# Two attentions and an MLP on one Trainium2 core: the second attention's heads in pairs on half arrays, maxima over two banks, the Q/K split on GpSimd

## The chip, the cores and the metric

The program runs on one of the eight cores of one Trainium2 chip. Its time is device microseconds of a whole execution, and lower is better. The median of three runs of the kernel before is 1608.34 us (1607.64 to 1608.5).

## What is computed

The reference is a stack of two cross-attention layers over batches of 256 x 512. The first layer (attention, output projection, norm and an MLP) is computed by code that the change does not touch. The second reads the first one's result as `query` and the context as `context`:

```
B, Cq, Lq = query.shape            # 8, 256, 512
H, D = 16, Cq // 16                # 16 heads of 16 channels
q = Wq @ query;  k = Wk @ context;  v = Wv @ context     # per batch
attn = softmax(einsum('bhdi,bhdj->bhij', q, k) * D**-0.5)
out  = einsum('bhij,bhdj->bhdi', attn, v)
return Wo @ out + bo + query
```

Everything is float32. To keep that accuracy with single-pass matmuls, an operand is split into a rounded high part and a low rest, and a product is the sum of three: hi x hi, hi x lo, lo x hi.

## The kernel before

`attention1` takes the 16 heads of a batch in four groups of four heads. One group of one batch is a **unit**: 32 units in all, eight batches of four. A loop body (`Fori`) holds two batches, with a first and a last turn written out apart.

A projection writes q (`Q`) or k (`K`) of two units at once into one PSUM bank. ScalarE rounds it to `srcA` (L1248), VectorE subtracts to get the low part (L1297), GpSimd makes the copy for the third product (L1350), and SyncE then moves each head's rows to `QKS` with three transfers per head (`STACK`, L1132): the three products of a head become one contraction of 3 x 16 rows, which lie at rows 0, 32 and 64, so that the matmul has 96 rows.

A unit then has these steps:

- **S** (L1174): q times k for each head, 16 matmuls of 512 columns. VectorE takes the row maximum of each bank (L1309). S of a unit runs three steps ahead of the unit's own ST.
- **M** (L1184): TensorE turns the maxima into rows, VectorE negates them (L1315), and SyncE writes them as row 96 of `QKS` (L1429). S of the unit must be done before, and the unit's first ST waits for the transfer.
- **ST** (L1200): the transposed scores with the maximum subtracted by that extra row, 16 matmuls of 512 columns into three PSUM banks in turn. ScalarE takes the exponential of each bank into `PT` (L1258). An ST may write its bank when the exponential of three banks before is done.
- **AV** (L1212): four times four heads' `PT` times V; the four heads stand side by side in the array as four tiles of 32 columns. V carries ones, so that the sums come with it. ScalarE copies the result to `O` (L1265), and GpSimd sends the sums through DRAM, has them inverted and spread (`R`, `SC`, L1369), and scales (`OH`, L1378).

`step` writes out the order by hand: eight **stages** per unit, each with one ST (two matmuls) and one S (two matmuls) of a later unit. Between them stand AV (four per unit), M (stage 5), the projections `Q`, `K` (odd units), `V` (four per batch) and `OUT` (two per batch), and `X`, the split of a batch's inputs (ScalarE L1239, GpSimd L1344). All engines walk the same list, so this is also the order of ScalarE's, VectorE's and GpSimd's work. S, Q, K, M, V and OUT share four PSUM banks in turn (`GEN`); `claim` waits until the use four banks before has been released.

Of the kernel before, what the change touches and what calls it, by code (L numbers as in the profile page):

```python
# [12 lines left out]

# [910 lines left out]

def attention1(nc, psum, query, context, w_q, w_k, w_v, w_out, b_out, y_out):
# [20 lines left out]
    HALVES = 2  # L946
    HKT = KT // HALVES
    NST = HALVES * HPG
    PIECES = NST * HKT
    ST_BANKS = 3  # L950
    OPS = 96
    GEN = (3, 4, 5, 6)
    OBANK = 7

    with ExitStack() as ctx:
# [12 lines left out]
        QKS = sb("QKS", [P, RING, HPG, 2 * L], F32R)  # L968
        PT = sb("PT", [P, NST, HKT * L])
        V = sb("V", [P, 2, KT, GROUPS // 2, 2, HPG, ROWS])  # L970
# [7 lines left out]
        srcA = sb("srcA", [P, 2 * L], F32R)  # L978
        srcB = sb("srcB", [P, 2 * L], F32R)
        srcC = sb("srcC", [P, 2 * L], F32R)  # L980
# [3 lines left out]
        mx = sb("mx", [P, KT, HPG])  # L984
# [3 lines left out]
        recips_d = nc.dram_tensor("recips_rows", (2, HPG, L), F32, kind="Internal").ap()  # L988


        stagew = PT[:, 0:3, 0:CT * C].rearrange("p m (t n) -> p m t n", t=CT)
        stageo = PT[:, 3, 0:CT * C].rearrange("p (g n) -> p g n", g=CT)
# [10 lines left out]
        gen_released = sem("gen_released")  # L1003
        x_loaded = sem("x_loaded")
        x_hi = sem("x_hi")
        x_lo = sem("x_lo")
        qk_hi = sem("qk_hi")
        qk_copied = sem("qk_copied")
# [10 lines left out]
        recips_loaded = sem("recips_loaded")  # L1019
        o_scaled = sem("o_scaled")  # L1020
# [6 lines left out]
        STACK = 16 * 3 * HPG  # L1027
        LAPS = TURN // RING

        USES = {"S": 2, "Q": 1, "K": 1, "M": 1, "V": 1, "OUT": 1}  # L1030

        AHEAD = 3
        PROLOGUE = [("XL", 0, 0), ("X", 0, 0), ("X", 0, 1), ("X", 0, 2), ("X", 0, 3), ("Q", 0, 0), ("K", 0, 0), ("STACK", 0, 0), ("STACK", 0, 2)]
        PROLOGUE += [("V", 0, n) for n in range(KT)] + [("XL", 1, 0)]
        PROLOGUE += [("S", 0, i) for i in range(NST)] + [("Q", 1, 0), ("K", 1, 0), ("M", 0, 0)]
        PROLOGUE += [("STACK", 1, 0), ("STACK", 1, 1)] + [("S", 1, i) for i in range(AHEAD)]
        PROLOGUE += [("STACK", 1, 2), ("STACK", 1, 3)]

        def step(lu, first, last):
# [5 lines left out]
            out = []  # L1045
            if lu % 2 == 0 and lu + 3 < units and before:
                out += [("STACK", lu // 2 + 1, 2)]
            out += [("RL", b - 1, 0)] * (g == 0 and not (first and b == 0))
            between = {2: [("V", b + 1, 2), ("V", b + 1, 3)] * more}.get(g, [])
            if lu % 2 == 1:  # L1050
                between = [("Q", (lu + 3) // 2, 0), ("K", (lu + 3) // 2, 0)] * (lu + 3 < units)
            if g == 3 and not (first and b == 0):
                between += [("OUT", b - 1, 0), ("OUT", b - 1, 1)]
            for i in range(NST):
                out += [("ST", lu, i)]
                if i < 2 and before:
                    out += [("AV", lu - 1, i + 2)]
                if i == 5:
                    out += [("AV", lu, 0)] + [("M", lu + 1, 0)] * (lu + 1 < units)
                    if lu % 2 == 1 and lu + 3 < units:  # L1060
                        out += [("STACK", (lu + 3) // 2, 0), ("STACK", (lu + 3) // 2, 1)]
                    if lu % 2 == 0 and lu + 3 < units and before:
                        out += [("STACK", lu // 2 + 1, 3)]
# [4 lines left out]
                if i == 2:  # L1068
                    out += between[0:1]
                    out += [("OC", lu // 2 - 2, 0)] * (lu % 2 == 0 and not (first and lu < 4))  # L1070
                if i == 3:
                    out += between[1:2]
# [430 lines left out]
```

## Time and profile before

| | |
|---|---|
| median of the runs | 1608.34 us |
| span of the profiled execution, first to last instruction | 1606.8 us |
| TensorE busy in the span | 1424.1 us (89%) |
| VectorE, ScalarE, GpSimd busy | 963.4, 664.0, 548.3 us |
| second attention, its first projection to the end | from about 1040 us |

The profiled execution's time outside its span is not shown; the median of the runs lies 1.5 us above its span, and a time below is that of a span plus 1.5 us. In the profile PE is TensorE's matmul, PEld its weight load, DVE VectorE, ACT ScalarE, POOL GpSimd, SPq SyncE's transfers. A timeline row is: start (us), duration (us), engine, line, operation, output<-input, count, and in brackets the idle time before it with what ended it. In a row with a count, the duration runs from the first's start to the last's end.

### The profile page before, as it was taken

To read this page: it belongs to the slowest core of one execution; us is meant where nothing else is said; L and a number is where in the kernel's file an instruction comes from. 1 tells how busy PE (TensorE), PEld (TensorE's weight loads), DVE (VectorE), ACT (ScalarE), POOL (GpSimd) and SP (SyncE) were. 2 spreads that over 40 slices of the span, in tenths; PEclk is the share of its full clock that TensorE was granted. 3 is DMA by queue.
4 is the path that set the end of the run, shared out by engine and by line. 5 is a ranking of instruction groups with operands and counts; after the bars stand their busy time and mean duration, and the time that the engine had idled before them with its cause. 6 is when DMAs were issued, how large, how long until landed. Compare 5 with 4: busy or idle time off the path is not lost. (4 is left out here: it accounts for less than half of the span.)

```text
span 1606.8 us, 23607 instructions
## 1 busy us (share of the span) xinstructions
PE 1424.1 (89%) x7712; PEld 987.0 (61%) x7712; DVE 963.4 (60%) x1494; ACT 664.0 (41%) x1190; POOL 548.3 (34%) x613
## 2 busy tenths in 40 slices
PE   5898988989898873699999999579999999999993
PEld 3676766767676642578888888445555555555542
DVE  5587877778787853432322321357777677776770
ACT  3333333333333320443222322226666666666672
POOL 3233533344353322361101010241634444435444
PEclk9899999999999976799999999769999999999997
DMA  5433334333343311521002010253343434533321
GB/s 182 103 102 87 101 102 110 104 87 90 93 107 87 90 40 55 174 79 67 12 1 79 0 53 0 79 93 67 81 104 77 110 82 86 118 79 86 63 63 52
DMA packets 73497, 130.35 MB, mean 81 GB/s; under 512 B 19848, under 2 KB 25616, under 8 KB 73392
## 3 DMA queue, kind: packets, MB, share of 16 engines
q1 hardware_dynamic: 65552, 122.37, 30.1%
q0 software_dynamic: 7168, 5.26, 1.3%
q10 hardware_dynamic: 672, 1.38, 0.5%
q8 instruction: 58, 0.95, 0.3%
q14 instruction: 47, 0.39, 0.1%
HBM read 52.45 MB, written 13.17 MB: 41 GB/s over the span
## 5 line engine op out<-in xcount | busy, mean ns | idle before, releaser
L1309 DVE TENSOR_REDUCE a_mx<-ps 128x1 f32<-128x512 f32 x512 | 321.4, 679 | 79.3 <-PE ps L1174 75.4
L1258 ACT ACTIVATE a_PT<-ps 128x512 f32<-128x512 f32 x512 | 273.3, 600 | 144.7 <-PE ps L1200 144.3
L244 POOL TENSOR_TENSOR a_PT<-a_PT 128x256 f32<-128x256 f32 (+1 forms) x128 | 148.9, 1192 | 296.0 <-PE ps L352 296.0
L841 DVE TENSOR_TENSOR m_g_lo<-m_g,m_g_hi 128x512 fp32r<-128x512 f32 x64 | 47.3, 740 | 265.9 <-ACT m_g_hi L787 265.3
L1200 PE MATMUL ps<-a_QKS 97*128 97x512 f32 x512 | 177.1, 416 | 9.7 <-ACT a_PT L1258 8.5
L1174 PE MATMUL ps<-a_QKS 96*128 96x512 f32 x512 | 177.0, 429 | 9.5 <-issue 8.7
L448 DVE TENSOR_REDUCE a_mx<-ps 128x1 f32<-128x512 f32 x256 | 163.2, 679 | 33.1 <-PE ps L305 32.8
L404 ACT ACTIVATE a_PT<-ps 128x512 f32<-128x512 f32 x256 | 137.9, 594 | 76.9 <-PE ps L332 75.2
L1174 PEld LDWEIGHTS ps<-a_QKS 96*128 96x128 f32 x512 | 92.8, 196 | 80.8 <-DVE a_mx L1309 43.2
L1200 PEld LDWEIGHTS ps<-a_QKS 97*128 97x128 f32 x512 | 93.2, 191 | 76.2 <-ACT a_PT L1258 60.0
L1212 PE MATMUL ps<-a_PT,a_V 128*32 128x512 f32 x1024 | 137.9, 611 | 0.9 <-ACT a_PT L1258 0.9
L783 ACT ACTIVATE m_g<-ps,m_b_col 128x512 f32<-128x512 f32 x64 | 44.1, 690 | 223.7 <-PE ps L35 223.6
L244 DVE TENSOR_TENSOR a_PT<-a_PT 128x256 f32<-128x256 f32 (+1 forms) x128 | 117.4, 975 | 7.5 <-PE ps L352 7.5
L393 ACT ACTIVATE a_srcA<-ps,a_bias 128x256 fp32r<-128x256 f32 x64 | 37.1, 583 | 176.4 <-DMA a_QKS<-a_srcC 91.6
L332 PE MATMUL ps<-a_QKS 98*128 98x256 f32 x512 | 87.5, 294 | 22.3 <-DMA a_QKS<-a_mrow 18.4
L33 PE MATMUL ps<-m_nT_hi,m_W_hi 128*128 128x512 f32 x256 | 101.2, 395 | 2.7 <-DVE m_nT_lo L835 1.6
L33 PE MATMUL ps<-a_hT_hi,a_W_hi 128*128 128x256 f32 (+1 forms) x256 | 88.2, 344 | 17.2 <-DVE a_hT_lo L433 17.1
L33 PE MATMUL ps<-m_W_hi,m_g_hi 128*128 128x512 f32 x256 | 100.5, 393 | 2.4 <-DVE m_g_lo L841 2.4
L332 PEld LDWEIGHTS ps<-a_QKS 98*128 98x128 f32 x512 | 79.3, 198 | 37.4 <-DMA a_QKS<-a_mrow 14.4
L34 PE MATMUL ps<-m_nT_lo,m_W_hi 128*128 128x512 f32 x256 | 100.7, 393 | 0.0
L35 PE MATMUL ps<-m_nT_hi,m_W_lo 128*128 128x512 f32 x256 | 100.6, 393 | 0.0
L34 PE MATMUL ps<-m_W_lo,m_g_hi 128*128 128x512 f32 x256 | 99.7, 389 | 0.0
(141 smaller groups left out, 2641.9 us busy)
## 6 DMA issues: line engine op xcount, KB each, us to landing
a_QKS<-a_srcA SPq DMA_DIRECT2D x126, 96.0 KB, 2.2
a_QKS<-a_srcB SPq DMA_DIRECT2D x126, 96.0 KB, 2.2
a_QKS<-a_srcC SPq DMA_DIRECT2D x126, 96.0 KB, 2.2
a_stage<-hT SPq DMA_DIRECT2D x32, 256.0 KB, 2.8
m_stage<-w SPq DMA_DIRECT2D x16, 512.0 KB, 4.5
a_QKS<-a_srcA SPq DMA_DIRECT2D x124, 64.0 KB, 2.4
a_QKS<-a_srcB SPq DMA_DIRECT2D x124, 64.0 KB, 2.4
a_QKS<-a_srcC SPq DMA_DIRECT2D x124, 64.0 KB, 2.4
```

The lines of the kernel that those rows point to most:

```text
L33: pe.matmul(out, w_hi, m_hi, start=first, stop=False)
L34: pe.matmul(out, w_hi, m_lo, start=False, stop=False)
L35: return pe.matmul(out, w_lo, m_hi, start=False, stop=last)
L244: eng.tensor_tensor(PT[:, head, 0:n], PT[:, head, 0:n], PT[:, head, n:2 * n], ALU.add).then_inc(step_sem, 1)
L332: mm = pe.matmul(psum[:, p % ST_BANKS, k * LAT:(k + 1) * LAT], QKS[0:98, slot, x, LAT + kt * P:LAT + (kt + 1) * P], QKS[0:98, slot, x, 0:L ...
L404: act.activation(PT[:, h % PT_HEADS, half * BANK:(half + 1) * BANK], psum[:, p % ST_BANKS, :], ACT.Exp, scale=SCALE).then_inc(exp_done, 1)
L448: dve.tensor_reduce(mx[:, q, x:x + 1], psum[:, GEN[(n + q) % len(GEN)], :], AX_X, ALU.max).then_inc(gen_released, 1)
L1174: pe.matmul(psum[:, bank, :], QKS[0:OPS, slot, x // 2, q * P:(q + 1) * P], QKS[0:OPS, slot, x // 2, L:2 * L], start=True, stop=True).then_ ...
L1200: pe.matmul(psum[:, s % ST_BANKS, :], QKS[0:OPS + 1, slot, j, L + kt * P:L + (kt + 1) * P], QKS[0:OPS + 1, slot, j, 0:L], start=True, stop ...
L1212: mm = pe.matmul(psum[j * ROWS:(j + 1) * ROWS, OBANK, :], V[:, b % 2, x, g // 2, g % 2, j, :], PT[:, half * HPG + j, k * L:(k + 1) * L], s ...
L1258: act.activation(PT[:, x, k * L:(k + 1) * L], psum[:, s % ST_BANKS, :], ACT.Exp, scale=SCALE).then_inc(exp_done, 1)
L1309: dve.tensor_reduce(mx[:, q, x // 2:x // 2 + 1], psum[:, GEN[(n + k) % len(GEN)], :], AX_X, ALU.max).then_inc(gen_released, 1)
```

## The change

- **Heads in pairs.** The three products of a head now lie in 48 rows without gaps. Two heads stand in `QKS`, at rows 0 and 64, and an S or an ST is a pair of matmuls, one on each half of the array's rows, into two banks. The number of matmuls is the same. The maximum's row is row 48 of each half, so M's rows go out in two transfers.
- **Maxima over two banks.** One VectorE instruction reduces both banks of an S: 8 per unit of 1024 elements in place of 16 of 512.
- **Banks.** `GEN = (3, 5)`: two slots of two banks. A use of a slot (an S, a Q, a K, two V, an OUT) waits for the use two before it. M no longer uses a slot but one of the three ST banks, and ScalarE copies and negates it.
- **Splits on GpSimd.** ScalarE only copies Q and K out of PSUM to `raw`; GpSimd does all of `SPLIT` (three casts and a subtraction). It also does the high parts of `X` and `OC`.
- **Fewer transfers.** `STACK` has 6 transfers of twice the size per unit where it had 12; the recips come back in 2 in place of 8.
- **Order.** AV stands in stages 1 (of the unit before), 3, 5 and 7; before in 0, 1 (of the unit before), 5 and 6. Q stands in stage 0 and K in 2; V in 2 and 4, two at once; OUT in 4 and 6.

```diff
     ST_BANKS = 3
-    OPS = 96
-    GEN = (3, 4, 5, 6)
+    GEN = (3, 5)
     OBANK = 7
+    AHEAD = 4
...
+            for i in range(NST):
+                out += [("ST", lu, i)]
+                if i == 0 and g == 0 and more:
+                    out += [("X", b + 1, 0), ("X", b + 1, 1)]
+                if i == 1 and before:
+                    out += [("AV", lu - 1, KT - 1)]
+                if i in (3, 5, 7):
+                    out += [("AV", lu, (i - 3) // 2)]
+                if i == 5 and lu + 1 < units:
+                    out += [("M", lu + 1, 0)]
+                u, part = lu + 1 + (i + AHEAD) // NST, (i + AHEAD) % NST
+                if u < units:
+                    out += [("S", u, part)]
+                if i == 0 and project:
+                    out += [("Q", (lu + 3) // 2, 0)]
+                if i == 2:
+                    out += [("K", (lu + 3) // 2, 0), ("SPLIT", (lu + 3) // 2, 0)] * project
...
+                if i in (2, 4) and g == 2 and more:
+                    out += [("V", b + 1, i // 2 - 1)]
+                if i in (4, 6) and g == 3 and not (first and b == 0):
+                    out += [("OUT", b - 1, i // 2 - 2)]
...
+                user = users[-len(GEN)] if len(users) >= len(GEN) else None
...
+                    if kind == "S":
+                        slot, q, pair = v % RING, x // PAIRS, x % PAIRS
+                        bank = claim(t, c, user)
+                        for a in range(2):
+                            rows = slice(a * HALF, a * HALF + STACKED)
+                            mm = pe.matmul(psum[:, bank + a, :], QKS[rows, slot, pair, q * P:(q + 1) * P],
+                                           QKS[rows, slot, pair, L:2 * L], start=True, stop=True)
+                        mm.then_inc(gen_filled, 1)
...
+                        dve.tensor_reduce(mx[:, v % 2, q, pair:pair + 3:2], psum[:, bank:bank + 2, :],
+                                          AX_X, ALU.max).then_inc(gen_released, 1)
...
+                    if kind == "SPLIT":
...
+                        wait_apart(pool, started[0], *waits)
+                        pool.tensor_copy(srcA[:, :, :], raw[:, :, :]).then_inc(src_hi, 1)
+                        pool.tensor_copy(srcM[:, 2, :], raw[:, 0, :])
+                        pool.tensor_copy(srcM[:, 1, :], raw[:, 1, :])
+                        pool.wait_ge(src_hi, t * (TURN // 2) + v + 1)
+                        pool.tensor_tensor(srcM[:, 0:4:3, :], raw[:, :, :], srcA[:, :, :].bitcast(F32),
+                                           ALU.subtract).then_inc(qk_split, 1)
...
+                    if kind == "M":
+                        wait_apart(sp, started[1], (exp_done, t * PER.piece + c.piece + 1))
+                        for a in range(2):
+                            row = HALF * a + STACKED
+                            sp.dma_start(QKS[row:row + 1, v % RING, :, 0:L].bitcast(F32),
+                                         mrow[2 * a:2 * a + 2, :].bitcast(F32)).then_inc(max_loaded, 16)
```

TensorE's order before, stages 1 and 2 of an odd unit with the first projection: L1200 is ST, L1174 is S, L33 the projection's first matmul, L1212 AV.

```order
L1212 MATMUL ps<-a1_PT,a1_V 32x512 x4
L1174 MATMUL ps<-a1_QKS 128x512 [waits a1_gen_released] x2
L1200 MATMUL ps<-a1_QKS 128x512 [waits a1_exp_done] x2
L1174 MATMUL ps<-a1_QKS 128x512 [waits a1_gen_released] x2
L33 MATMUL ps<-a1_X_hi,a1_W_hi 128x512 [waits a1_gen_released,a1_x_lo]
```

Now stages 1 and 2 of an odd unit, with the K projection: L1226 is ST, L1206 is S, L1237 AV, L34 the projection's first matmul.

```order
L1226 MATMUL ps<-a1_QKS 128x512 [waits a1_exp_done] x2
L1237 MATMUL ps<-a1_PT,a1_V 32x512 [waits a1_exp_done]
L1237 MATMUL ps<-a1_PT,a1_V 32x512 x3
L1206 MATMUL ps<-a1_QKS 128x512 [waits a1_gen_released]
L1206 MATMUL ps<-a1_QKS 128x512
L1226 MATMUL ps<-a1_QKS 128x512 [waits a1_exp_done] x2
L1206 MATMUL ps<-a1_QKS 128x512 [waits a1_qk_raw]
L1206 MATMUL ps<-a1_QKS 128x512
L34 MATMUL ps<-a1_X_hi,a1_W_hi 128x512 [waits a1_gen_released,a1_x_lo]
```

Both have an AV, an S, an ST and an S ahead of the projection. What moved is the release for which the projection waits: before it was the first of the two banks of the S behind AV; now it is the whole two-bank slot of that S (fourth and fifth row).

ScalarE's order at the end of a unit and around M now: L1273 is an exponential, L1279 the copy of the maxima's rows, L1286 the copy of AV's result.

```order
L1273 ACTIVATE a1_PT<-ps 128x512 [waits a1_st_filled] x3
L1279 ACTIVATE a1_mrow<-ps 4x512 [waits a1_max_loaded,a1_st_filled]
L1273 ACTIVATE a1_PT<-ps 128x512 [waits a1_av_done,a1_st_filled]
L1273 ACTIVATE a1_PT<-ps 128x512 [waits a1_st_filled] x3
L1273 ACTIVATE a1_PT<-ps 128x512 [waits a1_av_done,a1_st_filled]
```

Row L1279 is new here; before, VectorE did this work (L1315), and no exponential stood behind it. Behind L1279 stand the four exponentials of the unit's last two stages, and then the next unit's first.

## Rows read from the trace of the kernel before

**Rows 1.** Groups by line: busy us, mean ns of one, idle before.

```profile
L1369 POOL DMA_DIRECT2D a_recips<-recips_rows x127 | 61.0, 492 | 44.3 <-DMA recips_rows<-a_flat 41.4 <-issue 2.9
L1344 POOL TENSOR_TENSOR a_X_lo<-a_stage,a_X_hi 128x512 fp32r<-128x512 f32 x32 | 41.1, 1303 | 92.4 <-ACT a_X_hi L1239 92.2
...
L1350 POOL CAST a_srcB<-a_srcA 128x512 fp32r<-128x512 f32 x16 | 10.0, 622 | 14.3 <-ACT a_srcA L1248 14.2
```

**Rows 2.** Windows of one batch each, first and last of six.

```profile
1141.00:1206.90 65.90, 64.53 (x338) 36.49 (x336) 50.08 (x88) 42.97 (x82) 31.21 (x43) 1.00 0.46 96
...
1465.80:1530.00 64.20, 63.29 (x328) 35.70 (x329) 46.79 (x82) 39.49 (x76) 28.10 (x39) 0.97 0.37 74
```

**Rows 3.** TensorE's timeline in steady state.

```profile
1302.80 0.28 PE L33 MATMUL ps<-a_W_hi,a_X_hi 128*128 128x256 f32 x1
1302.92 0.29 PE L34 MATMUL ps<-a_W_lo,a_X_hi 128*128 128x256 f32 x1
...
1307.68 0.60 PE L1184 MATMUL ps<-a_ident,a_mx 128*4 128x128 f32 x4
1308.04 0.71 PE L1174 MATMUL ps<-a_QKS 96*128 96x512 f32 x2
1308.59 0.63 PE L1200 MATMUL ps<-a_QKS 97*128 97x512 f32 x2
1309.05 0.64 PE L1174 MATMUL ps<-a_QKS 96*128 96x512 f32 x2
1309.62 1.07 PE L1212 MATMUL ps<-a_PT,a_V 128*32 128x512 f32 x8
1310.62 0.74 PE L1200 MATMUL ps<-a_QKS 97*128 97x512 f32 x2
1311.19 0.63 PE L1174 MATMUL ps<-a_QKS 96*128 96x512 f32 x2
```

**Rows 4.** Timeline where both engines that empty PSUM ran without a pause.

```profile
1542.10 4.87 DVE L1309 TENSOR_REDUCE a_mx<-ps 128x1 f32<-128x512 f32 x8 [0.85 <-PE ps L1174]
...
1542.57 4.03 ACT L1258 ACTIVATE a_PT<-ps 128x512 f32<-128x512 f32 x8 [0.28 <-PE ps L1200]
```

**Rows 5.** Timeline where ST waits for exponentials.

```profile
1557.26 3.04 ACT L1258 ACTIVATE a_PT<-ps 128x512 f32<-128x512 f32 x6
...
1557.91 0.19 PEld L1200 LDWEIGHTS ps<-a_QKS 97*128 97x128 f32 x1 [0.73 <-ACT a_PT L1258]
...
1558.88 0.19 PEld L1200 LDWEIGHTS ps<-a_QKS 97*128 97x128 f32 x1 [0.21 <-ACT a_PT L1258]
...
1559.32 0.16 PEld L1212 LDWEIGHTS ps<-a_PT,a_V 128*32 128x32 f32 x8 [0.25 <-ACT a_PT L1258]
```

**Rows 6.** Timeline behind an AV, with ScalarE and VectorE idle.

```profile
1539.42 0.30 PEld L1174 LDWEIGHTS ps<-a_QKS 96*128 96x128 f32 x2 [0.84 <-DVE a_mx L1309]
...
1539.96 0.69 DVE L1309 TENSOR_REDUCE a_mx<-ps 128x1 f32<-128x512 f32 x1 [0.65 <-PE ps L1174]
1539.99 0.64 PE L1200 MATMUL ps<-a_QKS 97*128 97x512 f32 x2
1540.43 0.60 ACT L1258 ACTIVATE a_PT<-ps 128x512 f32<-128x512 f32 x1 [1.07 <-PE ps L1200]
```

**Rows 7.** Chain of the maxima's rows, start, us, what; then one SyncE issue.

```profile
1560.38 0.55 PE ps L1184 x4
...
1560.95 0.69 DVE a_mrow L1315
...
1561.66 1.86 DMA a_QKS<-a_mrow
...
1563.57 0.50 PE ps L1200
...
1535.16 0.63 SPq L1429 DMA_DIRECT2D a_QKS<-a_mrow  x1
```

**Rows 8.** Window in the first attention.

```profile
200.00:220.00 20.00, 16.64 (x96) 12.07 (x97) 13.07 (x22) 6.41 (x13) 5.34 (x7) 0.83 0.41 113
```

More of the change, by code:

```diff
@@ L14 @@
+from collections import namedtuple
 from contextlib import ExitStack
@@ L1044, in step @@
             before = not (first and lu == 0)
[L1045 to L1053, printed above, removed]
+            out = [("RL", b - 1, 0)] * (g == 0 and not (first and b == 0))
+            project = lu % 2 == 1 and lu + 3 < units
             for i in range(NST):
                 out += [("ST", lu, i)]
[L1056 to L1063, printed above, removed]
+                if i == 0 and g == 0 and more:
[6 more added lines that the diff above has]
+                    out += [("M", lu + 1, 0)]
                 u, part = lu + 1 + (i + AHEAD) // NST, (i + AHEAD) % NST
@@ L1085, in step @@
             return out
-        def counted(stages, n):
-            out = []
-            for stage in stages:
-                out.append((*stage, n))
-                n += USES.get(stage[0], 0)
-            return out, n
-        prologue, n0 = counted(PROLOGUE, 0)
-        first_turn, n1 = counted([s for lu in range(TURN) for s in step(lu, True, False)], n0)
-        PER_TURN = sum(USES.get(s[0], 0) for lu in range(TURN) for s in step(lu, False, False))
-        assert PER_TURN % len(GEN) == 0
@@ new lines, in counted @@
+        def counted(stages, c, users, ends):
+            out, users, ends = [], list(users), dict(ends)
+            for kind, v, x in stages:
+                user = users[-len(GEN)] if len(users) >= len(GEN) else None
+                if kind == "AV":
+                    user = ends[v, 2 * x + 1]
+                if kind == "STACK":
+                    user = ends.get((2 * v + x - RING, NST - 1))
+                out.append((kind, v, x, c, user))
+                c = after(kind, c)
+                if kind in ("Q", "K"):
+                    users.append((qk_raw, c.raw))
+                if kind in ("S", "V", "OUT"):
+                    users.append((gen_released, c.rel))
+                if kind == "ST":
+                    ends[v, x] = c.piece
+            return out, c, users, ends
@@ L1111, in walk, with is_first @@
             stage_of(TURNS - 1, last_turn)
+        def is_first(t):
+            return isinstance(t, int) and t == 0
         block = ctx.enter_context(nc.Block())
@@ L1189, in stages @@
                         if x == 0:
[L1190 to L1203 removed]
+                            pe.wait_ge(max_loaded, t * (32 * TURN) + 32 * (v + 1))
@@ L1204, in stages @@
+                        for a in range(2):
+                            bank = st_bank(t, c.piece + a)
+                            rows = slice(a * HALF, a * HALF + STACKED + 1)
+                            pe.matmul(psum[:, bank, :],
+                                      QKS[rows, slot, pair, L + kt * P:L + (kt + 1) * P],
+                                      QKS[rows, slot, pair, 0:L], start=True, stop=True).then_inc(st_filled, 1)
                     if kind == "AV":
                         g, b = v % GROUPS, v // GROUPS
-                        half, k = x // HKT, x % HKT
@@ L1326, in stages @@
                                                  op1=ALU.add).then_inc(gen_released, 1)
-            fill(dve, 0)
+            for slot in range(RING):
+                dve.memset(QKS[:, slot, :, L:2 * L].bitcast(F32), 1.0).then_inc(fixed_rows, 1)
             for m in range(4):
```

379 lines of the change are left out of this document (176 added, 203 removed).

## Prediction

> **What bounds the kernel now.** I looked first at the windows of one batch. Six of them follow each other, from 1141 to 1530 us: 389 us, 64.83 us each, 16.2 us per unit. In them TensorE is busy for 64.5 of 65.9 us at the full clock, VectorE for 50, ScalarE for 43, GpSimd for 31 [rows 2]. A busy TensorE need not be at its peak, so I then read TensorE's timeline for the steps from start to start: 0.46 us for a pair of S or ST behind another pair, 0.57 us where AV is next to it, 1.00 us for an AV, 0.36 us for M, 0.12 us for each of the six matmuls of a V [rows 3]. A stage without AV is 0.93 us and one with it 2.13 us, so four of each and M with its 0.45 us make 12.7 us; Q, K and OUT are six matmuls of 0.23 us, 1.38 us. A batch is thus 50.8 + 4 x 1.38 + 4 x 0.72 + 2 x 1.38 = 62 us of TensorE in a row, and only 3 us are waits. The kernel is bound by TensorE's stream, and every pair that runs in less time counts, until another wait takes its place. ScalarE could take an exponential each 0.50 us and VectorE a maximum each 0.61 us [rows 4], which is 8.1 and 9.8 us per unit.
>
> **What the pairs give, alone.** No row shows two matmuls on two halves of the rows. Bounds: 0.46 us a pair if they do not overlap [rows 3]; 0.23 us if they do. I take the overlap, since AV's eight matmuls, in four tiles of columns, take 1.00 us while one of them is 0.61 us long, so tiles do run beside each other. Behind an AV each half's weights must be loaded first, and the second load costs 0.10 us more (a pair behind AV is 0.57 in place of 0.46). By streaming alone a unit would lose 16 x 0.23 = 3.7 us and a batch come to about 50 us. That is a floor, not the forecast, because ST and S now wait.
>
> The Trainium skill, "TensorEngine Tiling (Array Packing)", Key Properties, says that a change of tiling mode drains the array. This speaks against the change: each projection now stands between two such changes, and did not before. The rows price the like change between pairs and AV at 0.11 us, and I add it on either side.
>
> **The stage loop.** ST's second matmul writes a bank whose exponential must be done, that of the first bank of the stage before. TensorE stands in order behind it. Take a stage with AV, from the moment the wait ends: AV's load 0.44 us later (1558.88 to 1559.32) [rows 5]; S's load 1.00 later; the next ST's first matmul 0.33 later (load 0.10, its half's S 0.23); its exponential starts 0.44 later (1539.99 to 1540.43) [rows 6]; it lets ST go 0.65 later (1557.26 to 1557.91) [rows 5]. Sum 2.86 us for two stages, where before it was 0.93 + 2.13 = 3.06. The two maxima (2.3 us, below) and four exponentials (2.0) fit. So three quarters of the gain is turned into this wait.
>
> **Maxima.** 1024 elements in one instruction: between 2 x 0.61 - 0.08 (one fixed part saved; 512 elements at 0.96 per ns are 0.53 of the 0.61) and 2 x 0.61 us. I take 1.14.
>
> **M.** Its load is at 1.44 us of stage 5; its rows reach the next engine 0.64 later (0.57 from its first matmul, 1560.38 to 1560.95 [rows 7], 0.07 for the load); ScalarE's copy 0.65, bounded by an exponential's; then two transfers in place of one, the second issued 0.63 later, 1.86 in flight, and 0.07 for both hand-overs [rows 7]: the next unit's ST may load at 5.29 us. TensorE itself would get there at 4.95 (S 1.80, ST 2.1, then ST of stage 7 let go at 3.25, AV 3.69, S 4.69). Before, the chain lasted 3.19 us from M's first matmul to ST's; now it lasts 3.88 and ends 0.3 us late in each unit. From 5.29: matmul 0.10, exponential 0.44, let go 0.65: stage 1 starts at 6.48. A unit without projections is 2 x 2.86 + 6.48 = 12.20 us, against 12.7.
>
> **Projections.** Here the gain goes. K stands behind S, ST, S and needs the slot of the first of these S. That S loads at 1.44; VectorE starts 0.54 later [rows 6], 0.10 more for the second half; 1.14; 0.07 to release. K loads at 3.29, 0.9 us after TensorE came free for it. Load and six matmuls are 1.48, the mode change 0.11, ST's second load 0.10: the next odd stage starts at 4.98 in place of 2.86, +2.12 (before: +1.38). V by the same steps (1.44 for 12 matmuls) +2.08, twice; OUT in stage 4 +2.12. Q in stage 0 waits for the maxima of stage 7 (load 4.69, released 6.54), and stage 1 starts at 8.23 in place of 6.48: +1.75. OUT in stage 6 hides M's wait: +1.72. Per batch 2 x (1.75 + 2.12) + 2 x 2.08 + 2.12 + 1.72 = 15.74 us.
>
> **GpSimd, SyncE, ScalarE.** A SPLIT is two casts' worth, two casts, and 1024 elements of subtraction: 4 x 0.62 + 2 x 1.30 = 5.1 us, ending about 5 us after K's copy; the stack is needed a unit later. X is 2 x (1.24 + 2.6) = 7.7 us at the head of a batch and delays the sums' transfer to about 8 us into the unit; their inverse is wanted by VectorE behind stage 7, at about 13 us, and is there at 12. In return six transfers of 0.49 us go [rows 1]. All of it is hidden; without the cover, VectorE's wait for the sums would stop S, some 1 us per batch for each us of lateness. SyncE issues 8 transfers of 0.6 us per unit in place of 13, M's ahead of the stack's. ScalarE loses X's and OC's high parts, which made most of the waits of 3 us per batch.
>
> **Sum.** A batch: 48.80 + 15.74 = 64.54 us against 64.83. Seven full batches: -2 us. The last batch, without most projections, comes to 50.5 us either way; start-up and tail I put at nothing, within 3 us (six issues of 0.49 less, two larger transfers and casts more). Span 1606.8 - 2 = 1605, and with the 1.5 us outside it 1606 us. Its own range, if each loop is off by 0.15 us and each projection by 0.3 (16 loops and 8 projections in each of 8 batches are 19 + 19 us), is 1568 to 1644.
>
> **Rivals.**
> *The maxima's slots are free when wanted, or TensorE takes the waits in parallel.* Then a projection costs 1.2 to 1.3 us as before and a batch is 48.8 + 9.9 = 58.7: -6.1 x 7 = -43, 1563 us; with the M wait gone too, 1555. For: VectorE is busy for only 50 of 65 us. Against: the order shows K waiting for exactly that S.
> *The halves do not overlap (slower).* Place: every S and ST. Price 0.24 us on each loop's S, 0.13 on each projection's wait, and a pair more in the M stage: 0.7 us per unit, 1.7 per batch in the projections, +4.5 x 7 and 3 for the last batch, 1641 us; with loads that are not taken ahead, 0.1 on each pair's way more, 1655. It decides from a pair of 0.25 us upwards. For: no row of this kernel shows row halves; against: column tiles overlap.
> The Trainium skill, "TensorE: Matmul & The Clock Gate", Part 3, has row tiles start about 4 ns apart; by that the second load's 0.10 us would go, an estimate of 1 us per batch.
> *The clock.* TensorE now pauses in each loop. In the first attention it was granted 0.83 in a window in which it was busy for 16.6 of 20 us [rows 8]. At 0.83, about 1.6 us of each loop would be a fifth longer, with the projections some 7.5 us per batch: 1662 us. Against: the pauses here are under 1 us each.
>
> **How the numbers follow.** Forecast case 0.45, slots free 0.25, no overlap 0.2, clock 0.1. What a measurement can tell from no change is 0.2%, 3.2 us. The forecast case lies on both sides of no change: 0.20 faster, 0.10 the same, 0.15 slower. With the first rival: faster 0.45, same 0.10, slower 0.45. The range leaves out the ends of the clock's case and of the free slots: 1550 to 1655.
>
> **What would show it.** S and ST of a pair starting 0.1 us apart or less (right) or 0.23 (no overlap). K, V and OUT idle for about 0.9 us behind VectorE's maximum. ST idle behind the maxima's transfer once per unit, 0.3 us. A batch of 64 to 65 us, TensorE's clock at 1.00. If a batch is under 60 us, my waits behind the maxima are wrong; if over 68, the pair or the clock is.

## The result and the profile after

The changed kernel takes 1646.11 us (median of 4, 1643.38 to 1648.69) against 1608.42 us: ratio 1.0229, interval 1.0214 to 1.0245. The forecast was 1606 us. The range, to 1655, holds the time only because of its rival cases; the case that I took for the likeliest missed by 40 us. The profiled execution has a span of 1641.7 us against 1606.8, a mean clock of 0.923 against 0.936.

Groups of the page after, busy us, mean ns of one, idle before; the last row is a transfer with its size and median us to landing:

```profile
L1311 DVE TENSOR_REDUCE a_mx<-ps 128x2 f32<-128x1024 f32 x256 | 302.2, 1217 | 191.0 <-PE ps L1206 191.0
...
L1226 PE MATMUL ps<-a_QKS 49*128 49x512 f32 x512 | 149.7, 461 | 24.7 <-ACT a_PT L1273 13.8
...
L1206 PE MATMUL ps<-a_QKS 48*128 48x512 f32 x512 | 125.6, 480 | 29.3 <-DMA a_QKS<-a_srcM 25.1
...
a_QKS<-a_srcM SPq DMA_DIRECT2D x128, 128.0 KB, 5.6
```

S (now L1206) waits for the stack's transfers, which it never did in a batch before. TensorE's timeline, which answers to [rows 3]; each row of S or ST (L1226) is a pair:

```profile
1238.40 1.06 PE L1237 MATMUL ps<-a_PT,a_V 128*32 128x512 f32 x8
1239.40 0.50 PE L1206 MATMUL ps<-a_QKS 48*128 48x512 f32 x2
1239.73 0.39 PE L1226 MATMUL ps<-a_QKS 49*128 49x512 f32 x2
1239.97 0.39 PE L1206 MATMUL ps<-a_QKS 48*128 48x512 f32 x2
1240.20 0.39 PE L1226 MATMUL ps<-a_QKS 49*128 49x512 f32 x1
1240.89 0.49 PE L1226 MATMUL ps<-a_QKS 49*128 49x512 f32 x1 [0.30 <-ACT a_PT L1273]
...
1250.58 0.39 PE L34 MATMUL ps<-a_W_hi,a_X_hi 128*128 128x256 f32 x1 [0.84 <-DVE a_mx L1311]
```

A pair takes 0.23 to 0.24 us from start to start in place of 0.46, and a row of two matmuls is 0.39 us long like the row of one at 1240.20, so both start together: the halves do overlap. A projection waits 0.84 us for the maximum, forecast was 0.9. So far the working holds. The head of a batch is another matter. SyncE's queue there:

```profile
1281.32 0.42 SPq L1450 DMA_DIRECT2D y<-a_res  x1
1281.98 0.62 SPq L1154 DMA_DIRECT2D a_QKS<-a_srcA  x1
...
1284.56 1.23 SPq L1154 DMA_DIRECT2D a_QKS<-a_srcM  x2
1286.12 0.44 SPq L1446 DMA_DIRECT2D a_res<-y_mlp  x1
1286.73 0.76 SPq L1154 DMA_DIRECT2D a_QKS<-a_srcA  x1
...
1289.44 1.24 SPq L1154 DMA_DIRECT2D a_QKS<-a_srcM  x2
1293.56 1.28 SPq L1442 DMA_DIRECT2D a_QKS<-a_mrow  x2
```

Two stacks, the output and the residual leave within 9 us. The first of the stacks could have left earlier. By their timelines, GpSimd ended its split at 1275.46, and SyncE had sent the maxima's rows, which stand ahead of it, by 1278.95:

```profile
1273.07 2.39 POOL L1359 TENSOR_TENSOR a_srcM<-a_raw,a_srcA 128x1024 fp32r<-128x1024 f32 x1
...
1277.76 1.19 SPq L1442 DMA_DIRECT2D a_QKS<-a_mrow  x2
```

It left at 1281.98, 3.0 us later, behind the output, whose last sum VectorE ends at 1281.17. That is the change's doing too, though the list of the change does not have it. In the kernel before, the stack's first twelve transfers stand in stage 5, ahead of the second `OUT`; now its first six stand in stage 6, behind it. The same place in the kernel before, one of its later batches:

```profile
1390.11 0.53 SPq L1132 DMA_DIRECT2D a_QKS<-a_srcA  x1
...
1397.88 0.41 SPq L1437 DMA_DIRECT2D y<-a_res  x1
```

The windows of 2 us there (granted clock, share of the DMA engines and GB/s are the last three):

```profile
1280.00:1282.00 2.00, 2.00 (x14) 0.61 (x14) 0.75 (x1) 1.09 (x2) 0.00 (x0) 1.00 0.00 0
1282.00:1284.00 2.00, 1.71 (x12) 0.75 (x14) 1.73 (x2) 1.42 (x3) 1.52 (x2) 1.00 0.95 324
...
1288.00:1290.00 2.00, 0.32 (x4) 0.00 (x0) 1.22 (x1) 1.09 (x2) 2.00 (x3) 1.00 0.98 117
...
1294.00:1296.00 2.00, 1.91 (x12) 0.53 (x11) 1.60 (x2) 1.54 (x4) 0.00 (x0) 1.00 1.05 131
1296.00:1298.00 2.00, 0.05 (x2) 0.00 (x0) 1.23 (x1) 0.00 (x0) 0.59 (x1) 1.00 0.16 18
1298.00:1300.00 2.00, 1.73 (x7) 1.23 (x8) 0.54 (x2) 1.09 (x2) 0.00 (x0) 0.90 0.09 21
1300.00:1302.00 2.00, 2.00 (x6) 0.94 (x4) 0.90 (x1) 0.36 (x1) 1.28 (x2) 0.50 0.04 5
```

The engines are full for 14 us, at about 120 to 130 GB/s once only the stack is left. And what stands behind them, from the timelines of TensorE, GpSimd and VectorE:

```profile
1290.52 0.50 PE L1206 MATMUL ps<-a_QKS 48*128 48x512 f32 x2 [2.20 <-DMA a_QKS<-a_srcM]
...
1298.28 0.61 PE L1226 MATMUL ps<-a_QKS 49*128 49x512 f32 x2 [2.22 <-DMA a_QKS<-a_mrow]
```

```profile
1297.32 0.59 POOL L1369 DMA_DIRECT2D a_flat<-sums_rows  x1 [5.47 <-DMA sums_rows<-a_O]
```

```profile
1299.46 0.35 DVE L1315 RECIPROCAL a_flat<-a_flat 128x32 f32<-128x32 f32 x1 [2.15 <-DMA a_flat<-sums_rows]
```

Three readers wait: S for its stack, ST for the maxima's rows (issued at 1293.56 into full engines), VectorE for the sums. Then the clock is granted at 0.50 (1.2 in place of 2.4 GHz) for some 3 us, and a matmul that took 0.23 us from start to start takes 0.43.

The unit is the measure that separates these. From one M to the next (starts of M's first transpose), the sixth batch of each kernel, us:

| kernel | unit 0 | 1 | 2 | 3 | batch |
|---|---|---|---|---|---|
| before | 17.25 | 17.13 | 14.15 | 15.74 | 64.27 |
| forecast's steps | 13.92 | 16.07 | 16.36 | 18.19 | 64.54 |
| after | 15.83 | 19.04 | 16.19 | 17.87 | 68.93 |
| stack's bytes gone | 14.13 | 15.97 | 16.18 | 17.90 | 64.18 |
| second stack behind the rows | 15.92 | 18.31 | 16.29 | 17.85 | 68.37 |
| projections behind AV | 15.13 | 20.43 | 13.92 | 16.72 | 66.20 |
| one-bank maxima | 15.24 | 16.82 | 15.14 | 16.28 | 63.48 |
| all corrections | 15.11 | 15.30 | 13.75 | 16.76 | 60.92 |

(The forecast's row is 12.20 with Q and K, two V, or Q, K and OUT added; the OUT of stage 6 falls into unit 0.) Units 2 and 3 are what was forecast; units 0 and 1 are not. One batch is a sample: the changed kernel's seven take 67.1 to 69.1 us, those with the second stack behind the rows 63.9 to 71.0. The 34.8 us between the unrounded spans are 4.5 up to the first M, 28.9 in the seven batches up to the 29th M, -0.8 in the last three units and 2.2 behind the last M.

### The profile page after: what moved, and what is told of

Its sections match the earlier page's. It is cut to its first block and busy times, and to the rows that moved or that the text cites. A ratio compares the mean times of both kernels' runs of the same rounds, so it can differ in the third digit from the quotient of the medians.

```text
span 1641.7 us, 22839 instructions
## 1 busy us (share of the span) xinstructions
PE 1384.1 (84%) x7712; PEld 910.8 (55%) x7712; DVE 908.8 (55%) x1144; ACT 656.7 (40%) x1174; POOL 584.1 (36%) x576
## 5 line engine op out<-in xcount | busy, mean ns | idle before, releaser
L1311 DVE TENSOR_REDUCE a_mx<-ps 128x2 f32<-128x1024 f32 x256 | 302.2, 1217 | 191.0 <-PE ps L1206 191.0
L1273 ACT ACTIVATE a_PT<-ps 128x512 f32<-128x512 f32 x512 | 270.9, 599 | 137.3 <-PE ps L1226 135.0
L449 DVE TENSOR_REDUCE a_mx<-ps 128x1 f32<-128x512 f32 x256 | 163.3, 679 | 33.6 <-PE ps L306 33.4
L1226 PE MATMUL ps<-a_QKS 49*128 49x512 f32 x512 | 149.7, 461 | 24.7 <-ACT a_PT L1273 13.8
L1206 PE MATMUL ps<-a_QKS 48*128 48x512 f32 x512 | 125.6, 480 | 29.3 <-DMA a_QKS<-a_srcM 25.1
L1237 PE MATMUL ps<-a_PT,a_V 128*32 128x512 f32 x1024 | 142.9, 631 | 0.2 <-ACT a_PT L1273 0.2
L1206 PEld LDWEIGHTS ps<-a_QKS 48*128 48x128 f32 x512 | 51.7, 197 | 129.3 <-issue 71.7
L1226 PEld LDWEIGHTS ps<-a_QKS 49*128 49x128 f32 x512 | 65.0, 195 | 85.5 <-ACT a_PT L1273 44.7
L34 PE MATMUL ps<-m_nT_hi,m_W_hi 128*128 128x512 f32 x256 | 101.2, 395 | 2.7 <-DVE m_nT_lo L836 1.6
L34 PE MATMUL ps<-a_hT_hi,a_W_hi 128*128 128x256 f32 (+1 forms) x256 | 88.8, 347 | 17.3 <-DVE a_hT_lo L434 17.1
L34 PE MATMUL ps<-m_W_hi,m_g_hi 128*128 128x512 f32 x256 | 100.5, 393 | 2.4 <-DVE m_g_lo L842 2.4
```

What stands on the lines that cost most here:

```text
L34: pe.matmul(out, w_hi, m_hi, start=first, stop=False)
L449: dve.tensor_reduce(mx[:, q, x:x + 1], psum[:, GEN[(n + q) % len(GEN)], :], AX_X, ALU.max).then_inc(gen_released, 1)
L1206: mm = pe.matmul(psum[:, bank + a, :], QKS[rows, slot, pair, q * P:(q + 1) * P], QKS[rows, slot, pair, L:2 * L], start=True, stop=True)
L1226: pe.matmul(psum[:, bank, :], QKS[rows, slot, pair, L + kt * P:L + (kt + 1) * P], QKS[rows, slot, pair, 0:L], start=True, stop=True).then_ ...
L1237: mm = pe.matmul(psum[j * ROWS:(j + 1) * ROWS, OBANK, :], V[:, b % 2, 2 * x + g // 2, g % 2, j, :], PT[:, x, j, :], start=(x == 0), stop=( ...
L1273: act.activation(PT[:, kt, 2 * a + pair, :], psum[:, p % ST_BANKS, :], ACT.Exp, scale=SCALE).then_inc(exp_done, 1)
```

## Experiments

Ratios are to the kernel before; each kernel is the changed one with the edit shown, but for the last.

| kernel | us | ratio, interval |
|---|---|---|
| stack's bytes gone | 1626.89 | 1.0105 (1.0088 to 1.0122) |
| same, first turn too | 1618.89 | 1.0064 (1.0041 to 1.0088) |
| second stack behind the rows | 1641.15 | 1.0204 (1.0187 to 1.0221) |
| and residual later | 1643.73 | 1.0185 (1.0131 to 1.0239) |
| sums first | 1649.34 | 1.0245 (1.0228 to 1.0263) |
| projections behind AV | 1627.24 | 1.0128 (1.0101 to 1.0155) |
| one-bank maxima | 1621.08 | 1.0082 (1.0065 to 1.0098) |
| both of these | 1625.49 | 1.0106 (1.0088 to 1.0123) |
| 64 KB, 8 partitions | 1770.16 | 1.0998 (1.0980 to 1.1016) |
| and second stack behind the rows | 1762.32 | 1.0961 (1.0929 to 1.0992) |
| and projections behind AV | 1706.11 | 1.0612 (1.0554 to 1.0671) |
| 64 KB, 16 partitions | 1677.41 | 1.0420 (1.0386 to 1.0454) |
| halves in turn | 1646.24 | 1.0242 (1.0227 to 1.0258) |
| one transfer for the rows | 1646.70 | 1.0227 (1.0199 to 1.0255) |
| X's high part on ScalarE | 1654.98 | 1.0284 (1.0268 to 1.0300) |
| four corrections | 1603.10 | 0.9970 (0.9941 to 0.9999) |
| all corrections | 1594.51 | 0.9919 (0.9906 to 0.9933) |
| kernel before, stack's bytes gone | 1608.78 | 0.9997 (0.9987 to 1.0006) |

### Is it the transfers?

```diff
+                    if small:
+                        dst, src = dst[:, :, 0:64], src[0:D, :, 0:64]
```

> The changed kernel with the stack's transfers, from the second turn on, shortened to 64 of 512 columns of 16 source rows (4 KB x 2 in place of 128 KB each): the six issues per unit and all waits stay, the bytes go. It leaves out most of the stack's data, so its output is not the reference's. Theory of the transfers: the 28 us that seven batches cost beyond the forecast are waits behind the stack's bytes (the stack's own landing, the maxima's rows and the sums' rows queued behind it) and the clock lost in them; a batch goes from 68.5 to about 65 us, and with seven of them changed the time to about 1622 us. Rival, waits for the two-bank maxima (or the clock by itself): those stay, so the time stays within 5 us of 1646.

It came to 1627. Four full batches have all their stacks shortened, the fourth to the seventh. Three of them have the units of the forecast (the sixth: 14.13, 15.97, 16.18, 17.90); the fifth lost 1.1 us more in its unit 0, behind an exponential. A window there, in which the changed kernel has a clock of 0.95 and a DMA share of 0.48:

```profile
1346.00:1415.00 69.00, 59.18 (x351) 27.05 (x347) 43.42 (x42) 42.50 (x81) 38.51 (x39) 1.00 0.16 51
```

The low clock has gone with the waits, although nothing was done about it. The projections' wait for the two-bank maxima stays (32.1 us between 1150 and 1500 us, 29.3 in the changed kernel), so that rival can't explain units 0 and 1. Two controls:

> The kernel before with the stack's transfers, from the second turn on, shortened to 128 of 1024 columns (8 KB each); it leaves out most of the stack's data. If the change made the waits for transfers: nothing changes here, 1605 to 1609 us, since no S or ST was seen waiting for a transfer in its batches. If they already cost there as much as in the changed kernel (19 us): 1590.

> The changed kernel with the stack's transfers shortened in the first turn too (all but those of the first four units); most of the stack's data is left out. The first batches were 67 us with full transfers and had one unit of 20.8 us in place of 16; with that and the wait behind it gone they come to 62 to 64 us each: 1627 - 8 = about 1619 us, and what then stays above the forecast of 1606 is the start (4 us), the tail (3 us) and the first batches, which I took for full ones and which took 61.6 us in the kernel before. If the first turn's stalls are no transfers: 1627.

1608.78 and 1618.89 (all stacks shortened but those of the first four units): the bytes cost the kernel before nothing, and the changed one 27 us. The change made this wait. Of the 12 us by which its span exceeds that of the kernel before, 8 are in the first batch, 69.8 us at a mean clock of 0.83 against 61.6 at 0.94; what holds it there is not shown.

### What of the transfers? Their place

```diff
                 if i == 2:
-                    out += [("STACK", lu // 2 + 1, 1)] * (lu % 2 == 0 and lu + 3 < units and before)
                 if i == 5 and lu + 1 < units:
                     out += [("M", lu + 1, 0)]
+                if i == 5:
+                    out += [("STACK", lu // 2 + 1, 1)] * (lu % 2 == 0 and lu + 3 < units and before)
```

> The second half of the stack is issued behind the maxima's rows of the same unit (stage 5) in place of stage 2; nothing else changes. Theory of the transfers: the rows of the maxima no longer queue behind twelve stack transfers, which gives back the 2.2 us wait of ST once per batch and part of the sums' delay, 2 to 3 us per batch, 15 to 20 us in all: about 1628 us. Rival: if the rows are late by ScalarE's copy or by the two issues and not by the queue, nothing changes (1646), and a later stack could stop S in the next unit by 1 to 2 us, 1655.

A small part: -5 us, not -18. ST's waits for the rows, in TensorE's own rows of the table of waits, fell from 9.5 us to 0.4, but S still waited at the head of a batch, and in the seventh batch the slow clock came behind it. Around that wait:

```profile
1490.00:1492.00 2.00, 0.14 (x2) 0.00 (x0) 1.18 (x1) 1.08 (x2) 2.00 (x3) 1.00 0.96 116
1492.00:1494.00 2.00, 1.59 (x12) 0.46 (x12) 1.05 (x1) 0.82 (x2) 1.68 (x2) 0.97 0.53 185
1494.00:1496.00 2.00, 2.00 (x12) 1.12 (x10) 0.21 (x2) 0.85 (x2) 0.59 (x1) 0.50 0.05 8
...
1506.00:1508.00 2.00, 2.00 (x14) 0.62 (x6) 0.08 (x1) 1.17 (x3) 1.22 (x2) 0.61 0.16 39
1508.00:1510.00 2.00, 1.05 (x7) 0.65 (x4) 2.00 (x2) 1.09 (x2) 0.56 (x1) 1.00 0.68 226
```

One wait of 2.26 us is followed by 13 us at half clock; the unit in it took 20.94 us, where its like at full clock takes 15.98. So a stall of 2 us can cost 7. It need not: that like, in the fourth batch of the same kernel, had the same wait ahead of it, and no low clock followed.

```profile
1287.25 0.50 PE L1207 MATMUL ps<-a_QKS 48*128 48x512 f32 x2 [2.29 <-DMA a_QKS<-a_srcM]
```

```diff
-            out = [("RL", b - 1, 0)] * (g == 0 and not (first and b == 0))
+            out = [("RL", b - 1, 0)] * (g == 1 and not (first and b == 0))
```

> Stack transfers of 128 KB as in the changed kernel; the second stack behind the maxima's rows, and the load of the 512 KB of the residual moved from the head of a batch to the head of its second unit. Theory of the burst (3 MB of stack, residual and output within 10 us keep the DMA engines full, and S, the rows and the sums wait in it): half of the burst goes, the 2.2 us wait of S at the head with it and the slow clock behind it, 3 to 4 us per batch: 1615 to 1625 us. If the residual's load does not matter: 1641, as with the move of the stack alone.

No gain that can be told: 1643.73, single runs from 1629.67 to 1650.78. S still waited 1.9 to 2.2 us at the head of each batch, so the residual's load does not cause it. The output's 512 KB, issued just ahead of the first stack, stay; the kernel with the projections behind AV, below, has them behind it.

```diff
-                    out += [("X", b + 1, 0), ("X", b + 1, 1)]
+                    out += [("X", b + 1, 0)]
                 if i == 2:
+                    out += [("R", lu // 2 - 1, 0)] * (lu % 2 == 0 and before)
+                    out += [("X", b + 1, 1)] * (g == 0 and more)
```

> On GpSimd the transfer of the sums is issued in stage 2 in place of stage 5, and the second half of X's split stands behind it. Theory: part of VectorE's wait for the sums (2.15 us in the batch looked at) goes, 1 us per batch, 1638 us; if what is late is the transfer itself, behind the stack's bytes, it starts 2 us earlier and still lands late: 1641 to 1646. If X's second half now delays K's projection, 1650.

No gain, 1649. VectorE's waits for the sums did fall between 1150 and 1500 us, from 8.5 to 3.3 us, so their issue was part of their lateness; but TensorE still waits 7.9 us for the stack and 7.5 us for the rows there (10.2 and 7.6 in the changed kernel).

### What of the transfers? Their shape and number

```diff
+                    for h in range(2):
+                        low = HALF * a + r * D + h * D // 2
+                        eng.dma_start(QKS[low:low + D // 2, u % RING, :, :].bitcast(F32),
+                                      src[h * D:(h + 1) * D].bitcast(F32)).then_inc(stack_loaded[u % RING], 16)
```

> The changed kernel with each stack transfer of 128 KB split in two of 64 KB (8 partitions each), twelve issues per unit in place of six, the same bytes. An issue takes 0.6 us, so they come at 107 GB/s as in the kernel before, and not at 213, which is more than the 120 to 130 GB/s at which the DMA engines were seen fully busy for 14 us at the head of a batch. Theory of the pace (a backlog of bytes delays what is issued behind it): landings fall from 5.2 to 5.6 us to about 2.5, the waits at a batch's head shrink, although the second stack and the maxima's rows are now issued later: 1630 to 1640 us. Rival, the issues themselves are the scarce thing: twelve in front of the maxima's rows make them later than before, 1655.

My idea of pacing was wrong, and so was the size of the rival: 1770. With the second stack behind the rows on top of it, and then with the projections behind AV as well:

> Both: 64 KB transfers and the second stack behind the maxima's rows. Nothing long stands ahead of the rows, neither in bytes nor in issues. Theory of the pace: nearly what the kernel with the shortened transfers had, in all batches: 64.5 us a batch, 1610 to 1620 us. If only the bytes matter, however paced: 1641, as with the move alone.

> The same with Q, K, V and OUT behind AV. The two theories add up if both are right: 27 us for the transfers and 2.3 + 1.2 us per batch for V, K and OUT (measured with the move alone: 13.9 and 16.7 us for the third and fourth unit against 16.2 and 17.9) and as much for Q and K of the first two: 58 to 60 us a batch, 1575 us, faster than the kernel before. If the later K makes the stack late again, 1600.

1762 and 1706, both far above what was expected. Next, the same number in the shape of the kernel before, and the large ones in another order:

```diff
+                    for pair in range(PAIRS):
+                        eng.dma_start(QKS[HALF * a + r * D:HALF * a + (r + 1) * D, u % RING, pair, :].bitcast(F32),
+                                      src[pair:2 * D:PAIRS].bitcast(F32)).then_inc(stack_loaded[u % RING], 16)
```

> The stack as twelve transfers of 64 KB again, but each of 16 partitions by 4 KB from 16 partitions, which is the shape of the kernel before (the slow run with 64 KB pieces had 8 partitions by 8 KB). Place and waits as in the changed kernel. If that run was slow by the shape of its pieces: landings of 2.4 us, and about 1640 to 1650 us, since two stacks in a row now keep SyncE for 15 us. If it was slow because twelve issues stand in front of S and of the maxima's rows: as slow as that run, 1740 to 1770 us.

> The same six transfers of 128 KB per unit in another order: partitions 0 and up, then 64 and up, in turn, in place of three for one half and three for the other. If the rate in a burst is limited by the few partitions that are written at once, it rises above 130 GB/s, landings fall below 5 us and the time to 1630. If not: 1646 within 5, landings as before.

1677.41, between the two: shape and number both count. The landings, as the kernel with 16-partition pieces and the changed one have them in 1300 to 1420 us (minimum, median, maximum):

```profile
DMA to landing us min/median/max: 2.2/2.3/4.3
```

```profile
DMA to landing us min/median/max: 3.2/5.2/7.1
```

The small pieces land in less than half the time, yet S waits 21.5 us for them where it waited 13.7: the last of twelve is issued 7 us after the first. The kernel before issued as many, 24 for two units, but in three places (12, 6 and 6), the first of them ahead of the output. For the pieces of 8 partitions a window of their kernel has this, with nothing but the stack in flight:

```profile
1332.00:1336.00 4.00, 1.75 (x13) 0.46 (x12) 2.20 (x2) 2.08 (x5) 3.84 (x5) 1.00 0.53 74
```

A share of 0.53 is about half of the engines. The Trainium skill, "DMA: Bandwidth & Descriptors", Why a DMA increments its semaphore by 16 and not by 1, has a transfer use as many engines, up to 16, as divide the slowest dimension of both sides; by that 8 partitions get 8 engines, and the trace agrees. For the whole burst of the changed kernel, at a share of 1.0 and 117 to 131 GB/s, "SBUF — State Buffer", Door 1, of the same skill has 16 adjoining partitions reach 4 of 16 ports, measured there at 104 GB/s; the trace is somewhat above that, and the measured rate is the one that counts here. Writing the two halves in turn, which was to raise the rate if the few partitions written at once set it, left the time (1646.24), the landings (median 5.1 us) and the 131 GB/s of a burst as they were. Whether the ports set the rate stays open, as no run here changes them alone.

### The slots

```diff
-                        dve.tensor_reduce(mx[:, v % 2, q, pair:pair + 3:2], psum[:, bank:bank + 2, :],
-                                          AX_X, ALU.max).then_inc(gen_released, 1)
+                        for a in range(2):
+                            dve.tensor_reduce(mx[:, v % 2, q, pair + 2 * a:pair + 2 * a + 1],
+                                              psum[:, bank + a, :], AX_X, ALU.max).then_inc(gen_released, 1)
```

with Q, K, V and OUT, which take one bank, waiting for the first release.

> The two-bank maximum undone alone: two instructions of 512 elements, each with its own release, and a projection, which takes one bank, waits for the first only. Theory of the slots: each of the 8 projections per batch starts 0.5 to 0.6 us earlier, S itself waits the 0.08 us longer that a second instruction costs: 4 us per batch, 1615 to 1620. If waits for transfers take it back at the head of the batch, half of it: 1632. If the slot isn't the limit: 1646, or 1650 for the 0.08 us.

As expected: 1621.08, 25 us faster. The projections' waits between 1150 and 1500 us in the changed kernel and in this one (us in total, times, longest):

```profile
PEld ps L34 <- DVE a_mx L1311: 38.7, 32, 1.3
...
PE ps L34 <- DVE a_mx L1311: 29.3, 37, 1.0
```

```profile
PEld ps L34 <- DVE a_mx L1314: 21.5, 32, 0.8
PE ps L34 <- DVE a_mx L1314: 10.9, 33, 0.4
```

The other way to free the slot is the place:

```diff
+                if i == 1 and project:
+                    out += [("Q", (lu + 3) // 2, 0)]
+                if i == 3 and project:
+                    out += [("K", (lu + 3) // 2, 0), ("SPLIT", (lu + 3) // 2, 0)]
+                if i in (3, 5) and g == 2 and more:
+                    out += [("V", b + 1, (i - 3) // 2)]
+                if i in (5, 7) and g == 3 and not (first and b == 0):
+                    out += [("OUT", b - 1, (i - 5) // 2)]
```

> Q, K, V and OUT are issued directly behind an AV and ahead of that stage's S (stages 1, 3, 5, 7) in place of behind an S. The slot that they take has then been released during AV. Theory of the maxima's slots: each projection waited 0.85 us for VectorE and 8 of them per batch give 6 us back, 45 in all: 1600 us. Theory of the transfers: the waits at the head of the batch stay and take some of it, since K's copy and the stack come one stage later, 3 us of the 6: 1622. If the stage loop, not the slot, sets the pace: within 5 us of 1646.

1627.24: units 2 and 3 lose 2.3 and 1.2 us, and unit 1 grows from 19.04 to 20.43. The waits for transfers took a part back, but not all of them. TensorE's waits for transfers between 1150 and 1500 us, in the changed kernel and in this one:

```profile
PE ps L1206 <- DMA a_QKS<-a_srcM: 10.2, 5, 2.5
PE ps L1226 <- DMA a_QKS<-a_mrow: 7.6, 4, 3.0
```

```profile
PE ps L1227 <- DMA a_QKS<-a_mrow: 14.4, 6, 3.3
```

S's wait for the stack is gone, with the same transfers of 128 KB. Half of `OUT` now stands in stage 7, behind the stack, so that the first stack leaves ahead of the output, 0.4 us behind the end of its split at 1269.65, and unit 0 is down from 15.83 to 15.13:

```profile
1270.06 0.63 SPq L1155 DMA_DIRECT2D a_QKS<-a_srcA  x1
...
1274.60 0.42 SPq L1451 DMA_DIRECT2D y<-a_res  x1
```

ST's wait for the rows grew in its place: the second stack still leaves just ahead of them.

> Projections behind AV and two one-bank maxima, each with its release. Both aim at the same wait of a projection for the slot: behind AV the slot is mostly free, so little is left for the earlier release. Theory of the slots: S too waits for the two-bank maxima less often; 1605 to 1620 us. If the two simply added: 1602.

Not added: 1625.49, above its range. Both work on one wait: with the projections behind AV, the table of waits has no matmul of a projection that waits for a maximum between 1150 and 1500 us (29.3 us in the changed kernel), and little is left for the second. What stays is ST's wait for the rows, 13.4 us there, with the slow clock behind it (unit 1 of the sixth batch takes 20.83 us).

### The smaller suspects

The maxima's rows in one transfer:

```diff
-                        for a in range(2):
-                            row = HALF * a + STACKED
-                            sp.dma_start(QKS[row:row + 1, v % RING, :, 0:L].bitcast(F32),
-                                         mrow[2 * a:2 * a + 2, :].bitcast(F32)).then_inc(max_loaded, 16)
+                        sp.dma_start(QKS[STACKED:P:HALF, v % RING, :, 0:L].bitcast(F32),
+                                     mrow[:, :].bitcast(F32)).then_inc(max_loaded, 16)
```

> The maxima's rows go out in one transfer (two partitions, 64 apart) in place of two issued 0.63 us apart. Theory of the prediction's term for M: ST stood 0.3 us late in each of 32 units for the second issue; with it gone 7 to 10 us, 1637 us, if a transfer to two partitions takes no longer than to one. Theory of the burst: where the rows queue behind the stack they land as late as before, and only the quiet units gain: 1641.

X's high part, on ScalarE in place of GpSimd:

```diff
+                        act.activation(X_hi[:, x, :, :], stage[:, x, :, :], ACT.Copy).then_inc(x_hi, 1)
```

> The high part of X back on ScalarE as in the kernel before; GpSimd keeps the subtraction: 2.1 us less on GpSimd at the head of each batch, two copies more (about 1.1 us each) in front of exponentials on ScalarE. If GpSimd's lateness with the sums and the stack costs time: 1 to 2 us per batch, 1635. If the sums are late by their flight only: within 5 us of 1646, up to 10 us slower for the exponentials that now wait.

The rows in one transfer: no change (1646.70, single runs 1638.81 to 1650.77). X's high part on ScalarE: 9 us slower, with units 0 and 1 of the sixth batch as before (15.81 and 19.11). Taking that work from GpSimd gives no time back.

### All of it together

> All four together: stack behind the rows, residual one unit later, projections behind AV, one-bank maxima. If the causes are separate they add: 1646 - 25 (half release) - 10 (behind AV, what is left of it) - 20 (transfers) = about 1590 us, faster than the kernel before. If a stall at the head of the batch stays, it costs 5 us per batch with the slow clock behind it: 1625.

> All corrections: second stack behind the rows, residual one unit later, projections behind AV, one-bank maxima with a release each, one transfer for the rows. Without the last it was 1603. If the second issue of the rows costs 0.3 us in each unit: 1595. If a transfer to two partitions saves nothing: 1603 within 3.

1603.10 with single runs from 1593.76 to 1614.41, then 1594.51: the last kernel is 0.8% faster than the one before and 3.1% faster than the changed one. The transfer of the rows, worth nothing by itself, is worth 0.3 us here in unit 1 (15.55 to 15.30 in the sixth batch) and unit 2 (14.05 to 13.75). Two windows of it:

```profile
1278.00:1346.00 68.00, 64.41 (x370) 28.47 (x366) 47.47 (x81) 45.17 (x86) 36.68 (x38) 1.00 0.58 111
1346.00:1415.00 69.00, 65.96 (x379) 29.04 (x374) 47.90 (x81) 45.75 (x87) 41.76 (x44) 1.00 0.51 104
```

TensorE is busy for 95% and 96%, against 98% in [rows 2] and 87% in the changed kernel's second window (60.20 of 69 us), at the full clock, with the same 128 KB transfers: their size could stay once their place was right. The projections' move took S's wait at the head, and the second stack's move took ST's wait for the rows, each seen alone above. Of both waits 0.4 us is left between 1150 and 1500 us; one of 2.5 us for the stack, at 1148.6, stays.

## Why the prediction was wrong

- **Pairs.** Right: 0.23 to 0.24 us, and 0.33 behind an AV. By the Trainium skill, "TensorEngine Tiling (Array Packing)", Key Properties, a change of mode drains the array; the trace shows the 0.1 us more behind an AV that the rows had before, and no run tells whether that is a drain. The rival without overlap falls, although its 1641 to 1655 us fit the total. The total alone would have proved the wrong story.
- **Stage loop, maxima, projections.** Right within 0.1 us: 2.93 against 2.86 us for two stages (1283.23 to 1286.16), two maxima in 2.36 us (1.18 each against 1.14), 0.84 against 0.9 us of wait, and with the bytes gone 64.18 us a batch against 64.54. That the slots are not free when wanted is right too, and it is worth the 25 us that the one-bank maxima give back.
- **M.** The 0.3 us of wait for the second issue were seen only in the corrected kernel; in the changed one other waits cover it.
- **GpSimd, SyncE, ScalarE: this step failed**, at "the stack is needed a unit later", "M's ahead of the stack's" and "all of it is hidden". I counted SyncE's issues, which fell from 13 to 8, and had no term for how long a transfer of twice the size is in flight, nor for what stands ahead of the stack in SyncE's order. The first stack's last transfer is issued at 1285.2 and S wants it at 1288.3: with the landing of the kernel before, 2.4 us, it is there at 1287.6; with about 5.3 us it comes at 1290.5, the 2.2 us of wait. The stack left 3.0 us late behind the output; ahead of it, it would by the same count have been there at 1287.5 in spite of its size, and with the projections behind AV, where it is ahead, S does not wait. Twice the bytes per issue of 0.6 us also doubles the pace, from 64 to 128 KB, about 107 to 213 GB/s, more than the engines took; a queue builds up in which the rows and the sums stand. "M's ahead of the stack's" is true of the first stack alone: the second stands in stage 2, and M's rows in stage 5 queue behind it. I had given 24 transfers in three places and 12 in two the same cover. The bytes are worth 19 us in the batches of the later turns and 27 in all.
- **The clock.** The rival had the wrong place. The loops of units 2 and 3, with their pauses of 0.3 to 0.9 us, ran at 1.00; stretches at 1.2 GHz came behind single longer waits, but not behind all. In the changed kernel the wait of 2.20 us at 1290.52 was followed by none until the next wait, that of 2.22 us at 1298.28 by 3 us, and one of 1.38 us (ST behind an exponential, at 1353.37) by 7 us.
- **Start and tail.** "Nothing, within 3 us" failed: 4.5 us more up to the first M and 2.2 behind the last. Before the first S everything is in a row: SPLIT on GpSimd, six large transfers (the first S waits 11.45 us for the stack). The first two batches, which I took for 64.8 us, took 61.6 us each before, so their loss, 5.5 us each, is larger than a full batch's.
- **The sign.** "If over 68, the pair or the clock is" pointed astray: the seven batches averaged 68.1 us, and the pair was right.

Not settled: the size of the low clock's share, since no run changes the clock alone. An upper bound, as an estimate: over the seven batches the mean granted clock was 0.946 against 0.985 before, which is 51 and 14 us at half speed. TensorE loses at most half of the 37 us between them, so of the 28.9 us at most 19 are the clock's. Nor is it shown what slows the first batch, and the output's place is shown only together with that of the projections.

## What to carry to other kernels

When transfers are merged, count bytes per issue against what the DMA engines take, and date each landing against its first reader; fewer issues can mean a longer queue. An order in which a small urgent transfer stands behind a large one that nobody awaits should be turned round, and so should one in which a transfer that is ready stands behind another that still waits for its data, as the stack did behind the output. And when a total fits a rival, look at a part that the rival would change (here the start-to-start time of a pair) before believing it.

## What the runs showed of the hardware

Two fp32r matmuls of 48 rows and 512 columns on the two halves of the rows take 0.23 to 0.24 us a pair. A transfer of 128 KB (16 partitions of 8 KB) in a row of six lands in 5.2 to 5.6 us, one of 64 KB (16 of 4 KB) in 2.3; the same 64 KB as 8 partitions of 8 KB made the kernel 93 us slower still. A wait of 2.26 us was followed by 13 us of TensorE at half clock although it was busy again; one of 2.29 us in the same kernel was followed by none.
